# Rearranging the beginning of a two-layer transformer kernel: fills moved to later turns, the Hadamard product of a weight moved to the front, its butterflies moved into the first turn

### What does this kernel compute?

```python
x = L0_attn_x                                              # (8, 256, 256)
mod = (_silu(L0_c) @ L0_wmod).reshape(8, 6, 1, -1)         # sa, ca, ga, sb, cb, gb; the gates ga, gb are kept off zero
h = _layernorm(x) * (1 + ca) + sa
x = x + ga * attn0(h)                                      # 32 heads of 8, 8 KV heads, rope, causal
h = _layernorm(x) * (1 + cb) + sb
x = x + gb * (fwht(silu(h @ W1.T) * (h @ W3.T)) @ W2.T)    # hidden 1024, Walsh-Hadamard over it
...
# layer 1: attention with one KV head; then 16 experts (inner 176), top 6, and a shared expert
out, _ = lax.scan(body, jnp.zeros_like(x), (w13, w2, combine.T))
out = out + _swiglu(x, sw13, sw2)
```

### Which lines change?

- ScalarE no longer fills sums 1 and 2 at its beginning. SyncE does it, one in turn 4 and one in turn 5. The small pad rows go to SyncE too, behind its loads. The waits on these fills are split to match.
- The first two row fills of turn 0 (`init_rows`, 4.6 MB each) move from the turn's first ScalarE instruction to behind its first `minus_max_T` copy.
- W2 is loaded ahead of the layer 0 modulation weights, and TensorE multiplies it first, ahead of the modulation.
- The three butterfly steps move from ahead of the first turn into it: one ahead of `gates(0)`, the others behind the first and the second block of maxima.
- ScalarE's high part of W2 moves to behind its fourth `q_stack` copy of turn 0. GpSimd splits W13 first and W2 second.

```diff
 # SyncE
             sp.dma_start(XA[:, 0:TT, :], x[0:T, :].rearrange("(n p) d -> p n d", p=P)).then_inc(ld_x, 16)
-            sp.dma_start(WMOD[:, 0, :, :], wmod[:, 0, :, :]).then_inc(ld_mod, 16)
...
             sp.dma_start(W2RAW, w2).then_inc(ld_w2, 16)
+            sp.dma_start(WMOD[:, 0, :, :], wmod[:, 0, :, :]).then_inc(ld_mod, 16)
...
+            sp.dma_start(xs[EXP * REGION:XROWS, :], padrows).then_inc(rows_ready, 16)
+            for h in range(SUMS):
+                sp.dma_start(acc[h][NTOK:AROWS, :], padrows[:, 0:D]).then_inc(rows_ready, 16)
...
                 gate_row(0, 0, ia)
+                if 4 <= ia < 3 + SUMS:
+                    h = ia - 3
+                    sp.wait_ge(rows_ready, 16 * (NB + SUMS + h))
+                    sp.dma_start(acc[h][0:NTOK, :].rearrange("(n p) d -> p n d", p=P),
+                                 spread(padrows[:, 0:D].rearrange("p (a d) -> p a d", a=1), 1, NTT)).then_inc(rows_ready, 16)
 # GpSimd
             def setup_splits():
+                po.wait_ge(w13_split, 1)
+                po.tensor_tensor(W13L[:, :, :, :], W13RAW[:, :, :, :], W13H[:, :, :, :].bitcast(F32), ALU.subtract)\
+                    .then_inc(w13_split, 1)
                 po.wait_ge(w2_split, 1)
                 po.tensor_tensor(W2LO[:, :, :], W2F[:, :, :], W2HI[:, :, :].bitcast(F32), ALU.subtract)\
                     .then_inc(w2_split, 1)
-                po.wait_ge(w13_split, 1)
...
 # ScalarE
-            act.dma_start(xs[EXP * REGION:XROWS, :], padrows).then_inc(rows_ready, 16)
-            for h in range(SUMS):
-                act.dma_start(acc[h][NTOK:AROWS, :], padrows[:, 0:D]).then_inc(rows_ready, 16)
-            for h in range(1, SUMS):
-                act.dma_start(acc[h][0:NTOK, :].rearrange("(n p) d -> p n d", p=P),
-                              spread(padrows[:, 0:D].rearrange("p (a d) -> p a d", a=1), 1, NTT)).then_inc(rows_ready, 16)
...
-                act.wait_ge(w2_done, 1)
-                nc.scalar.activation(W2HI[:, :, :], W2F[:, :, :], ACT.Copy).then_inc(w2_split, 1)
...
-                for part_ in {0: (0, 1), 1: (2, 3), 2: (4, 5), 3: (6, 7)}.get(b, ()):
+                for part_ in {1: (2, 3), 2: (4, 5), 3: (6, 7)}.get(b, ()):
                     init_rows(part_)
...
                 evac_qst(3)
+                if b == 0:
+                    act.wait_ge(w2_done, 1)
+                    nc.scalar.activation(W2HI[:, :, :], W2F[:, :, :], ACT.Copy).then_inc(w2_split, 1)
...
                 evac_nmT(0)
                 if b == 0:
+                    for part_ in (0, 1):
+                        init_rows(part_)
 # VectorE
-            dve.wait_ge(w2_ping, 1)
-            for h, src, dst in ((1, W2PING, W2RAW), (2, W2RAW, W2PING), (4, W2PING, W2F[:, :, :])):
+            def hadamard(h):
+                if h == 1:
+                    dve.wait_ge(w2_ping, 1)
...
                 if b == 0:
+                    hadamard(1)
                     gates(0)
                 for n in range(6):
                     maxima(n)
                     if b == 0:
+                        if n < 2:
+                            hadamard(2 << n)
                         if n < 3:
                             mod_rows(1, n)
 # TensorE
+            pe.wait_ge(ld_consts, 32)
+            pe.wait_ge(ld_w2, 16)
+            for a in range(HT):
+                ins = mm(PS[:, 4 + a // 2, (a % 2) * D:(a % 2 + 1) * D], had, W2RAW[:, a, :], start=True, stop=True)
+            ins.then_inc(w2_ps, 1)
             pe.wait_ge(cs_ready, 1)
             pe.wait_ge(ld_mod, 16)
             for c in range(3):
                 mod_rows(0, c)
-            pe.wait_ge(ld_consts, 32)
             mod_cols(0)
             xnT(0, "attn", 0, B_XNT)
-            pe.wait_ge(ld_w2, 16)
-            for a in range(HT):
-                ins = mm(PS[:, 4 + a // 2, (a % 2) * D:(a % 2 + 1) * D], had, W2RAW[:, a, :], start=True, stop=True)
-            ins.then_inc(w2_ps, 1)
```

More of the change, by code:

```diff
@@ L687, in setup_splits @@
                     .then_inc(w2_split, 1)
-                po.wait_ge(w13_split, 1)
-                po.tensor_tensor(W13L[:, :, :, :], W13RAW[:, :, :, :], W13H[:, :, :, :].bitcast(F32), ALU.subtract)\
-                    .then_inc(w13_split, 1)
             def early(n):
@@ L709, in send @@
                 if b == 0:
-                    po.wait_ge(rows_ready, 16 * (NB + 2 * SUMS))
+                    po.wait_ge(rows_ready, 16 * (NB + SUMS + 1))
                 for tt in range(TT):
@@ L790, in _ @@
                 if i == 0:
+                    po.wait_ge(rows_ready, 16 * (NB + 2 * SUMS))
                     for par in range(2):
@@ L1218, in _ @@
             dve.memset(VA[:, :, :, DH:DH + 1], 1.0).then_inc(consts_ready, 1)
-            dve.wait_ge(w2_ping, 1)
-            for h, src, dst in ((1, W2PING, W2RAW), (2, W2RAW, W2PING), (4, W2PING, W2F[:, :, :])):
-                v = src.rearrange("p (n s h) d -> p n s (h d)", s=2, h=h)
-                o = dst.rearrange("p (n s h) d -> p n s (h d)", s=2, h=h)
+            def hadamard(h):
+                if h == 1:
+                    dve.wait_ge(w2_ping, 1)
+                source, to = {1: (W2PING, W2RAW), 2: (W2RAW, W2PING), 4: (W2PING, W2F[:, :, :])}[h]
+                v = source.rearrange("p (n s h) d -> p n s (h d)", s=2, h=h)
+                o = to.rearrange("p (n s h) d -> p n s (h d)", s=2, h=h)
                 dve.tensor_tensor(o[:, :, 0, :], v[:, :, 0, :], v[:, :, 1, :], ALU.add)
```

### What did one profiled run look like?

How to read it: one execution, slowest core, us unless ns; L and a number is a source line. 1 busy time by engine, 2 the same in 40 slices (tenths; PEclk the granted TensorE clock), 3 DMA queues, 4 the chain that set the end, 5 groups by cost and what they waited for, 6 DMA issues and landing times. The chain is left out here.

```text
span 1015.8 us, 20892 instructions
## 1 busy us (share of the span) xinstructions
PE 871.3 (86%) x6418; PEld 699.7 (69%) x6418; DVE 704.2 (69%) x2231; ACT 477.5 (47%) x1259; POOL 444.9 (44%) x478
## 2 busy tenths in 40 slices
PE   0787978989999999999999979887889999999940
PEld 0333755766766767768667659777879999999930
DVE  0574572683885866957858756688878888887828
ACT  0223325326344354273353544465657777776620
POOL 0142204134135454462553454553147777777740
PEclk9965997979999999899899999898989999999975
DMA  9893291550741101111110112782567878888867
GB/s 351 307 331 103 94 298 45 189 198 7 252 149 36 39 28 42 37 30 36 56 40 27 39 37 80 236 256 90 168 146 134 143 142 140 141 143 135 139 126 253
DMA packets 72793, 133.04 MB, mean 131 GB/s; under 512 B 8144, under 2 KB 63056, under 8 KB 71264
## 3 DMA queue, kind: packets, MB, share of 16 engines
q1 hardware_dynamic: 45296, 57.39, 19.0%
q0 software_dynamic: 20592, 28.72, 15.5%
q10 hardware_dynamic: 6800, 45.60, 13.3%
HBM read 96.13 MB, written 77.51 MB: 171 GB/s over the span
## 5 line engine op out<-in xcount | busy, mean ns | idle before, releaser
L795 POOL DMA_INDIRECT ffn_sums<-tile_y,tile_index x111 | 172.5, 1554 | 91.9 <-ACT tile_y L1048 38.8
L2073 PE MATMUL psum<-moe_weights,hT_ffn_high 128*128 (+1 forms) x572 | 130.7, 351 | 7.2 <-DVE hT_ffn_low L1608 6.9
L1285 DVE TENSOR_REDUCE minus_max<-psum 128x2 f32<-128x512 f32 (+1 forms) x192 | 119.1, 682 | 14.5 <-PE psum L1917 7.2
L712 POOL DMA_INDIRECT expert_rows<-token_rows,places x96 | 96.4, 1004 | 51.1 <-issue 25.6
L681 POOL TENSOR_TENSOR hid_low<-hid,hid_high 128x256 fp32r<-128x256 f32 x64 | 47.0, 735 | 145.4 <-ACT hid_high L848 145.3
L2073 PEld LDWEIGHTS psum<-moe_weights,hT_ffn_high 128*128 128x128 f32 x572 | 92.1, 195 | 10.5 <-issue 8.0
L1356 DVE COPY ctx_raw<-psum 128x256 f32<-128x256 f32 x64 | 27.1, 424 | 81.9 <-PE psum L1969 81.6
L1608 DVE TENSOR_TENSOR hT_ffn_low<-psum,hT_ffn_high 128x256 fp32r<-128x256 f32 x127 | 53.8, 424 | 36.9 <-ACT hT_ffn_high L1056 35.9
L1909 PE MATMUL psum<-mask_bf,ident_bf 128*128 128x256 bf16 (+1 forms) x192 | 49.2, 327 | 29.0 <-DVE minus_max L1285 19.7
L2073 PE MATMUL psum<-moe_weights,hT_ffn_low 128*128 (+1 forms) x286 | 70.6, 328 | 0.0
L1019 ACT ACTIVATE hid<-psum 128x176 f32<-128x176 f32 x143 | 45.2, 316 | 45.5 <-PE psum L2073 38.0
(11 more groups left out here) (279 smaller groups left out, 2489.5 us busy)
## 6 DMA issues: line engine op xcount, KB each, us to landing
expert_rows<-in_padrows ACTq DMA_DIRECT2D x8, 4608.0 KB, 25.1
tile_rows<-expert_rows SPq DMA_DIRECT2D x111, 144.0 KB
moe_raw<-in_moe SPq DMA_DIRECT2D x6, 1216.0 KB, 6.7
acc_rows<-ffn_sums SPq DMA_DIRECT2D x24, 256.0 KB, 6.3
ffn_sums<-in_padrows ACTq DMA_DIRECT2D x2, 2048.0 KB, 36.6
setup_area<-in_wmod SPq DMA_DIRECT2D x2, 1536.0 KB, 12.6
w_raw<-in_w SPq DMA_DIRECT2D x1, 2048.0 KB, 21.4
setup_area<-in_wo SPq DMA_DIRECT2D x1, 2048.0 KB, 8.8
```

Source lines behind the costliest of these rows:

```text
L712: po.indirect_dma_start(xs[:, :], bass.IndirectOffsetOnAxis(ap=IDX[par][:, tt, k:k + 1], axis=0), HR[:, par, tt, :], None).then_inc(sent[p ...
L795: po.indirect_dma_start(acc[i % SUMS][:, :], bass.IndirectOffsetOnAxis(ap=IX[:, i:i + 1], axis=0), YS[:, i % 4, :], None, compute_op=ALU.a ...
L1285: dve.tensor_reduce(to, B_MAX[gg].rearrange("p (r t) -> p r t", r=REP if u == 0 else 2), AX.X, ALU.max, negate=True).then_inc(s["max_done" ...
L2073: ins = mm(out, x(k, xs_), w(k, ws), start=(n == 0), stop=(n == 5), skip_group_check=True)
```

### What were the times without the change?

| | before |
|---|---|
| median of 3 runs | 1012.97 us |
| profiled execution, time | 1017.49 us |
| profiled execution, span | 1015.8 us |
| busy in the span: PE, DVE, ACT, POOL | 871.3, 704.2, 477.5, 444.9 us |
| PE busy from 0 to 20, 20 to 50, 50 to 75, 75 to 100 us | 0, 18.65, 19.62, 18.67 us |
| granted TensorE clock from 30 to 40, 50 to 75, 75 to 100 us | 1.00, 0.66, 0.54 |
| DMA share from 0 to 10, 10 to 20, 20 to 30, 30 to 40 us | 0.77, 1.07, 1.00, 1.09 |

### What was predicted before the run?

The prediction took the setup, which nothing overlaps until the first turn, to bound the kernel: 26 us gained there less some 14 given back in the first turn, about 12 us faster, 1000 us, range 991 to 1008.

### What happened to the run time?

New time over old: 1.0134, so slower.

The changed kernel is slower: 1029.39 us (4 runs, 1027.48 to 1031.06) against 1014.72 us for the kernel before in the same comparison (4 runs). The ratio is 1.0134, with a 95% interval of 1.0099 to 1.0168. The prediction was 1000 us, with a range of 991 to 1008.

A forecast was written before the change was run, and what follows sets the result against it.

The forecast's parts named there:

- The setup is the path, and shortening it pulls in everything behind it: Ahead of the first turn: nothing overlaps the setup, so the first key expansion starts near 28 us, 26 us earlier.
- The modulation product: In the setup: it can begin near 11.5 us in place of 24.9, which is 13 us.
- From there to the key projection: In the setup: taking the factor's product and its copy out ahead of the first hT gives about 5 us.
- VectorE's work: In the setup: 4 us from six butterflies no longer ahead of the first rotation, 4 us from `qk_low` not held up.
- The butterflies take room in the first turn: In the first turn: six butterflies on VectorE, which sets its maxima, add 7.4 us, of which gaps take about 2.5.
- VectorE's gaps: In the first turn: idle time on VectorE takes about 2.5 us of the butterflies' 7.4.
- GpSimd's 9 us split holds a gate operation of VectorE: In the first turn: VectorE's two-input gate operations fall into GpSimd's 8.84 us split and wait, costing 6 us.
- The 4.5 us split: In the first turn: GpSimd's 4.49 us split may hold VectorE for 2 us more.
- The row fills cost the small transfers 1 to 2 us: In the first turn: 9.2 MB of row fills in flight beside the small transfers before the first scores cost 1 to 2 us.
- The two fills by SyncE are hidden: In turns 4 and 5: the fills take about 10 us of issue each, early in a turn, and should be hidden.
- The path named for a slower kernel: SyncE, stuck in two fills, delays row transfers in turns 4 and 5 by 10 us each; turn 0 holds full; 1020 us.

### Why was the prediction wrong?

The main cause of the slowdown is the two 4.6 MB fills of `expert_rows` that moved from the start of the first turn to behind the first copy of the transposed maxima. There they are in flight while SyncE stores the gate rows and then moves the 16 KB rows that the first scores need. The store took 10.1 us where it had taken 1.5, the transfer behind it 16.5, and TensorE stood idle for 23 us. With these fills alone put back, the changed kernel took 1008.4 us, 21.0 less than its 1029.4; with these fills alone moved in the kernel before, it went from 1015.7 to 1033.0; with one of the two put back, the changed kernel took 1015.0.

Point by point:

- **The setup is the path, and shortening it pulls in everything behind it.** Right, and somewhat too large. The first key expansion was forecast 26 us earlier and came 21.6 earlier (32.23 for 53.87 us). The modulation product was put at the landing of its weights, 11.5 us, 13 earlier than before. They landed at 13.4, and the product of W2 with the Hadamard matrix, now ahead of it, took 5.86 us, so that it began at 15.6, 9.3 earlier. From there to the key projection 7.4 us were gained, forecast as 5. From the key projection to the expansion VectorE's work was to give 8 and gave 5.0: the key projection took 3.42 us for 1.91, and the expansion then came right behind TensorE's query projection (28.63 to 32.30 us).
- **The butterflies take room in the first turn.** Right: six operations of 1.20 to 1.22 us, 7.3 in all. They and the holds below filled 4.1 us of VectorE's gaps, forecast as 2.5: from the start of the first key expansion to the start of the last maxima it was idle for 7.0 us before and for 2.9 after.
- **GpSimd's 9 us split holds a gate operation of VectorE.** Right, and larger than the 6 us forecast: 8.91 us for an operation that takes 0.41. The prediction had it only for operations with two inputs; it was one with a single input that was held. The 4.5 us split held a cast for 3.05 us, forecast as 2 more; in the kernel before it took 0.16. The hold lay on the path: in the kernel with the fills put back, GpSimd's large split begun after the gates took another 6.4 us off (1002.0 us; the runs of the two kernels overlap), and the stretch from the gate operations to the first scores shrank by 6.5 in the traces. The Trainium skill, page SBUF — State Buffer, section SBUF: two separate sides, states that VectorE and GpSimd share a pair of ports as an exclusive lock, held for a whole instruction. By that rule the held operation can run only when the split is over, and the trace agrees: it ended at 47.9 us, the split at 47.6.
- **The row fills cost the small transfers 1 to 2 us.** This is the step that failed. The wait was seen, and the transfers on it were the right ones, but no row stood behind its size, which suits a 16 KB transfer that shares the bandwidth. The kernel before had one: with the same fills in flight its first store of gate rows took 10.5 us, and its second, as they landed, 1.5. From the maxima's side the first scores could have begun at 76.2 us (the last maxima began at 74.84, and in the kernel before the scores followed 1.34 us behind that point); they began at 97.86. The term was 21.7 us, more than ten times the one forecast. The step also didn't count that the two small transfers are in series, the second being issued when the first has landed.
- **The two fills by SyncE are hidden.** Right, for another reason than the one given: their issue took 0.63 us each, not 10, and the distance between the two kernels stayed at 12.5 to 12.7 us from the first turn to the last. The path named for a slower kernel, SyncE stuck in these fills, did not occur; the slowdown came from the other fills.

The sum with the measured terms, at the first scores: 21.6 us gained ahead of the turn; 7.3 for the butterflies, 8.5 and 2.9 for the two holds, and 21.7 for the fills lost in it, 40.4 in all. That would be 18.8 us late; 12.8 was seen, and the medians differ by 14.7. Of the remaining 6 us, 4.1 are the gaps that VectorE filled; the other 1.9 are a remainder. Without the fills the first turn gave 12.8 us back, where the forecast had 12.9. That this sum came out is partly luck: the holds were 11.4 us for 8, and the gaps and the remainder made up for it.

Why a small transfer suffers so much is shown in part. From 74 to 78 us the fills' queue moved 1.57 MB in 32 packets, 49 KB and about 2.6 us of an engine each (130.2% of 16 engines' 4 us), and the store's 8 packets went among them; 8 more, nearly empty, followed from 78 to 82 us. With one fill in flight instead of two the store took 9.4 us, hardly less than 10.1, though the row transfer, made as that fill ended, took 3.7 instead of 16.5. So for the store it isn't the amount still to be moved that counts. The Trainium skill's page DMA: Bandwidth & Descriptors, section Queues, rings and completion order, states that each DMA engine takes turns between queues packet by packet, a whole packet at a time; by that rule a small transfer waits for a large packet at each of its own steps, and the traces agree on the turns. With the fills put back and GpSimd's large split late, SyncE's queue moved 107 packets from 46 to 59 us, just as many as the fills' queue beside it, though they held 0.09 MB against 4.47; when the fills were over, it moved 160 in one microsecond. The size of the wait isn't fully accounted for: 1.5 us and one packet of 2.6 for each of the store's two rounds make 6.7, and it took 10.1. Fills cut into smaller packets were not tried, so what those would give back stays open.

### What carries over to other kernels?

Before moving a large transfer, list the small ones that will be in flight beside it, and above all those that are in series (store, wait, load): count a wait of its own for each of them (9 to 17 us here, 22 with small fills ahead of it in its own queue), not their share of the bandwidth. The trace at hand may have the price already, at a place where nobody waits for it. Put bulk fills where no engine is about to wait for a small transfer; issued 36 us earlier the same two fills held up nothing on the path. That holds as long as the rest comes late enough: with VectorE's hold gone as well, VectorE waited 2.05 us for a store made beside them. And when work moves ahead of a GpSimd operation of 9 us, look at which VectorE operations from SBUF to SBUF now start inside it.

### What was not expected of the hardware?

- A 16 KB store took 1.5 us alone and 9.3 to 10.5 us beside one or two 4.6 MB copies from HBM to HBM that another engine had issued; behind small fills in its own queue as well it took 11.5 and 22.5. The next 16 KB transfer took 16.5 us beside the copies.
- Beside such a copy the other queue moved one packet for each of the copy's, 107 and 107 in 13 us, though they held less than 1 KB and 42 KB on average.
- A one-input VectorE operation on 8 partitions x 512 elements took 8.91 us beside a two-input GpSimd operation, and 0.41 without it. The reductions of PSUM were not held: in the kernel before, four of them took 2.48 us beside the 8.84 us split, as without it.
- TensorE's granted clock differed between executions of kernels that are alike up to there: with the same instructions the query projection took 3.67 us at a clock of 1.00 and 5.28 us where the stretch from 28 to 32 us was granted 0.50. That is 1.6 of the 3.2 us by which the first key expansion came later.
